# TensorE adds the row maxima to remade packed queries, and ScalarE copies them, in layer 1, batch 1 of an eight-core transformer kernel

## The chip, the cores and the metric

The kernel runs on the 8 cores of one Trainium2 chip. Each core takes two of the 16 sequences (256 tokens of 128 values each) and works alone. Each core has TensorE (matmuls), VectorE, ScalarE, GpSimd and SyncE (which issues DMAs), with separate instruction streams that meet at semaphores. The metric is the time in microseconds (us) of the slowest core; lower is better. Below, "batch 0" and "batch 1" are the two sequences of a core, and "layer 0" and "layer 1" the two attention layers with what follows each.

## The reference

The input x is 16 x 256 x 128 in float32. Four blocks are added to it, each on a layer norm of x:

```
x = x + L0_attn(layernorm(x))   # 16 heads of 8 dimensions, softmax, output product
x = x + L0_ffn(layernorm(x))    # 8 experts 128 -> 512 -> 128, relu, entmax gates
x = x + L1_attn(layernorm(x))   # 16 heads of 8, biases, rotary embedding, softmax
x = x + L1_ffn(layernorm(x))    # 128 -> 384 -> 128, silu(gate) * up, int weights
```

The change touches the softmax of the second attention:

```
scores = einsum('bhtd,bhsd->bhts', q, k) / sqrt(hd)
attn   = softmax(scores, axis=-1)
out    = einsum('bhts,bhsd->bhtd', attn, v)
```

The softmax subtracts each row's maximum before the exponential. The kernel finds those maxima with a first product, and then has the subtraction done inside a second product, through one more row of the packed queries and keys.

## The kernel before, in words

**Packing.** 16 heads are four groups of four. For each group, queries and keys lie in `pack` as a tile of 128 partitions (32 to a head) x 256 tokens: rows with high and low parts of the head's 8 dimensions, and a row that is zero in the queries and -1 in the keys. In layer 1, batch 1 TensorE makes this tile: for each group and side (steps q10 to q13 and k10 to k13) two fp32r matmuls multiply 0/1 matrices `places` with the high and low parts in `qk_parts` (line 680), and ScalarE copies the sum from PSUM to `pack` (line 780, through the helper at line 738).

**One group of attention**, g = 0 to 3:

- score_pair (line 564), twice, two heads each: 4 matmuls from `pack` into two PSUM banks.
- max_of (line 948), twice: VectorE reduces the 128x1024 scores to row maxima, into one column per head of `top`, which is zero elsewhere.
- step m (line 687): TensorE waits for the group's second maximum, transposes the two 128x128 halves of `top` into a PSUM bank, and VectorE adds this to the packed queries in place (line 1091). The product of that row with the key row of -1 is minus the maximum.
- exp_pair (line 577), twice: 4 matmuls with queries and keys swapped, into two banks. The first of a group waits for step m.
- ScalarE takes the exponential of 128x1024 values to `probs` (line 738, "probs"), twice.
- value_group (line 599): 16 matmuls of `val` with `probs`; ScalarE copies the result to `heads_T`.

After the four groups come transposes back (O, line 660), a division by the row sums on VectorE, another transpose (C, line 665), the output product (J, line 671), a layer norm (F) and the feed-forward part (F0 to F2, Fd; lines 705, 708, 714), and the store.

**Order.** Each engine runs a list that is written out by hand: tables give every step of every engine a slot number, and the engine's program loops over the slots. So an engine takes its steps in a fixed order, and a step that waits holds up all behind it. `SINGLE_AT` places the m steps on TensorE, `SCALAR_AT` those of ScalarE, `VECTOR_AT` those of VectorE. The eight PSUM banks are also given by tables, and a step waits until the former user of its bank has released it.

The orders around the change (layer and batch in brackets, p the half of a group):

- TensorE: values of group 2 [1,0]; m10 [1,1]; scores of group 1 p1, group 2 p0, group 2 p1; values of group 3 [1,0]; exps of group 0 p0; m11; O1a [0]; exps of group 0 p1, group 1 p0; O1b [0]; exps of group 1 p1; scores of group 3 p0; m12; values of group 0; scores of group 3 p1; exps of group 2 p0, p1; values of group 1; m13; C1 [0]; two fill-in matmuls; exps of group 3 p0, p1; values of group 2; J1 [0]; a fill-in matmul; values of group 3; O1a, O1b of batch 1.
- VectorE: maximum of group 0 p1; P1v; maximum of group 1 p0; m10; maxima of group 1 p1, group 2 p0; m11; maximum of group 2 p1; four steps of O1 [0]; maximum of group 3 p0; m12; maximum of group 3 p1; m13; J1 [0].
- ScalarE: probs of group 3 [1,0]; heads of group 2 [1,0]; heads of group 3 [1,0]; probs of group 0 p0, p1, group 1 p0, p1; heads of group 0; probs of group 2 p0, p1; C1 [0]; heads of group 1; probs of group 3 p0, p1; heads of groups 2 and 3.

The bank of values of group 3 [1,0] was last used by values of group 2 [1,0], so it waits for ScalarE's copy of that one's heads.

Of the kernel before, what the change touches and what calls it, by code (L numbers as in the profile page):

```python
# [24 lines left out]
F32R = mybir.dt.float32r  # L25
# [10 lines left out]
T = 256  # L36
TC = T // P
# [151 lines left out]
    (1,): [3122, 3278, 3388, 3554, 3798, 3835, 3978, 4120],  # L189
}  # L190

SCALAR_AT = {('P0x', 0): 257, ('P0k', 0): 307, ('P0q', 0): 324, ('P0v', 0): 342, ('q00', 0): 380, ('q01', 0): 392, ('q03', 0): 403,
# [7 lines left out]

VECTOR_AT = {('places', 0, 0): 235, ('places', 0, 1): 284, ('places', 0, 2): 290, ('places', 0, 3): 295, ('places', 0, 4): 301,
# [47 lines left out]
    0, 0, 0, 0, 0, 0, 0, 0, 0, 0]  # L249

PACKED_BY_PE = [(0, 0), (1, 1)]


SLOTS = 8000
# [8 lines left out]
def pair_count(l, b, g, p):  # L263

    return PAIRS * quad_number(l, b, g) + p + 1
# [78 lines left out]
def build(nc, t, out):  # L344
    ctx = ExitStack()
    with ctx:
# [185 lines left out]
        def _(pe):  # L532
# [98 lines left out]
            def single(name, b):  # L631
# [13 lines left out]
                elif name in ("P1q", "P1k"):  # L645
                    if b == 0:
                        pe.wait_ge(S["third_loaded"], 16)
                    for w in range(2):
                        last = mm(o[:, w * T:(w + 1) * T], wqk1[:, int(name == "P1k"), w, :], xT[b][:, :], start=True, stop=True)  # L649
                elif name in ("P0v", "P1v"):  # L650
                    if (name, b) == ("P1v", 0):
                        pe.wait_ge(S["third_loaded"], 16)
                    for c in range(TC):
                        last = mm(o[:, c * P:(c + 1) * P], xT[b][:, c * P:(c + 1) * P], wv[int(name[1])], start=True, stop=True)
                elif kind == "O":
                    l, c = int(name[1]), "ab".index(name[2])
                    for g in (HG - 2, HG - 1):
                        pe.wait_ge(freed(f"V{l}{g}", b), freed_count(f"V{l}{g}", b))
                    for g in range(HG):
                        last = tr(o[:, g * P:(g + 1) * P], heads_T[b][:, g, c * P:(c + 1) * P], ident)  # L660
                elif kind == "C":
                    for c in range(TC):
                        half = f"O{name[1]}{'ab'[c]}"
                        pe.wait_ge(freed(half, b), freed_count(half, b))
                        last = tr(o[:, c * P:(c + 1) * P], heads[b][:, c, :], ident)
                elif kind == "J":
                    l = int(name[1])
                    if l == 0 and b == 0:
                        pe.wait_ge(S["second_loaded"], 16)
                    for c in range(TC):  # L670
                        last = mm(o[:, c * P:(c + 1) * P], headsn_T[b][:, c * P:(c + 1) * P], wo[l], start=True, stop=True)
                elif kind in "qk":

                    l, g = int(name[1]), int(name[2])
                    w = "qk".index(kind)
                    if name in ("q00", "k00"):
                        pe.wait_ge(S["places_made"], sum(len(rows) for rows in PLACES))
                    wait_low(pe, l, b, w)
                    for n in range(2):
                        last = mm(o[:, 0:T], places[:, 2 * w + n, g, :], qk_parts[b][:, 2 * w + n, :].bitcast(F32R), start=(n == 0), stop=(n == 1))  # L680
                elif kind == "m":

                    l, g = int(name[1]), int(name[2])
                    pe.wait_ge(S["max_done"], pair_count(l, b, g, PAIRS - 1))
                    for c in range(TC):
                        half, maxima = o[:, c * P:(c + 1) * P], top[b][:, g, c, :]
                        last = tr(half, maxima, ident)  # L687
                elif name == "R":
                    for c in range(TC):
                        last = mm(o[:, c * E:(c + 1) * E], xT[b][:, c * P:(c + 1) * P], wr, start=True, stop=True)  # L690
                elif name == "GT":
                    pe.wait_ge(S["ent_step"][b], ENT_STEPS)
                    for c in range(TC):
                        last = tr(o[0:E, c * P:(c + 1) * P], gates[b][:, c, :], ident)
                elif name == "B2":
                    for c in range(TC):
                        last = mm(o[:, c * P:(c + 1) * P], gate_T[b][:, c * P:(c + 1) * P], b2, start=True, stop=True)
                elif name in ("F0", "F1", "F2"):
                    c = int(name[1])
                    if b == 0:  # L700
                        pe.wait_ge(S["ffn_made"], 2)

                    pe.wait_ge(S["xF_hi_made"][b], 1)
                    for w in range(2):
                        mm(o[:, w * T:(w + 1) * T], wgu_r[:, w, c, :], xF_hi[b][:, :], start=(w == 0), stop=False)
                    pe.wait_ge(freed("Fx", b), freed_count("Fx", b))
                    for w in range(2):
                        last = mm(o[:, w * T:(w + 1) * T], wgu_r[:, w, c, :], xF_lo[b][:, :], start=False, stop=(w == 1))
                else:

                    for k in range(HC):
                        pe.wait_ge(freed(f"F{k}", b), freed_count(f"F{k}", b))
                        for c in range(TC):
                            last = mm(o[:, c * P:(c + 1) * P], f_hid[b][:, k, c * P:(c + 1) * P], wd[:, k, :],  # L714
                                      start=(k == 0 and c == 0), stop=(k == HC - 1 and c == TC - 1))
# [20 lines left out]
        def _(act):  # L736
# [16 lines left out]
            def single(name, b):  # L753
# [19 lines left out]
                elif name == "P0v":  # L773
                    act.wait_ge(S["val_cleared"][b], 2)
                    ready()
                    f(head_values(val[b]), o[:, 0:TC * P].rearrange("p (h v) -> p h v", v=HD)).then_inc(freed(name, b), 1)
                elif name[0] == "q":

                    ready()
                    f(by_side(int(name[1]), b, 0)[:, int(name[2]), :], o[:, 0:T]).then_inc(freed(name, b), 1)  # L780
# [454 lines left out]
```

## Time and profile before

| | |
|---|---|
| Median of 3 runs | 150.32 us (150.32 to 150.49) |
| The profiled execution's own time | 150.22 us |
| Its span on the slowest core, first to last instruction | 148.4 us |
| Spans of the 8 cores | 148.0 to 148.4 us |
| Busy: TensorE matmuls / VectorE / ScalarE / GpSimd | 95% / 65% / 58% / 24% |

The 1.8 us between the span and the profiled execution's time lie outside the instructions of the core. In the rows, PE is TensorE, PEld its loading of weights, DVE is VectorE, ACT ScalarE and POOL GpSimd. Times are us from the start of the span. A timeline row merges consecutive instructions of one kind ("x4"): its first number is the start of the first, the second the time until the end of the last. Matmuls overlap: a matmul's own duration is near 0.27 us, whatever its shape, while the next can start after less than half of that. So the distance of starts is what a matmul takes of TensorE, and it is (length of the merged row - duration of one) / (count - 1).

### The profile page before, as it was taken

The page shows a single profiled execution, that of the slowest core. Times are in us where ns is not written, and L with a number is a line of the kernel's source. Part 1 is how long each engine was busy: PE and PEld are TensorE (multiplying, and loading weights), DVE is VectorE, ACT ScalarE, POOL GpSimd, SP SyncE. Part 2 cuts the span into 40 slices and gives each one's busy share as a digit, 9 for nine tenths or more (in the row PEclk, how much of TensorE's full clock was granted, in tenths as well). Part 3 has the DMA queues.
Part 4 walks back from the last instruction along what each step waited for, and adds up shares of the span by engine and source line. Part 5 has one row for each costly group of instructions (what it writes and reads, how often), then busy time and mean ns, then how long its engine had stood idle before and what let it go on. Part 6 is the DMA issues. An engine that isn't in the chain of part 4 may idle for free.

```text
span 148.4 us, 3280 instructions; the slowest of 8 cores (148.0 to 148.4 us)
## 1 busy us (share of the span) xinstructions
PE 141.4 (95%) x1254; PEld 108.3 (73%) x1254; DVE 96.8 (65%) x249; ACT 86.0 (58%) x168; POOL 35.2 (24%) x42
## 2 busy tenths in 40 slices
PE   7889999989999999999999999999999999999992
PEld 2277455555899995999998999998467756548392
DVE  6588987795927611463297715815979989536891
ACT  3159969766666495465753453355648859864230
POOL 7487991015180000011650100000220000010100
PEclk9999999999999999999999999999999999999999
DMA  5899649950000000000000060000000000000002
GB/s 81 235 265 280 249 150 129 355 207 0 2 4 0 0 0 4 0 0 4 0 0 4 0 211 3 0 7 0 0 4 0 0 0 4 0 0 4 0 0 71
DMA packets 4350, 8.45 MB, mean 57 GB/s; under 512 B 368, under 2 KB 2672, under 8 KB 4336
## 3 DMA queue, kind: packets, MB, share of 16 engines
q1 hardware_dynamic: 4336, 8.25, 19.2%
q8 instruction: 10, 0.16, 0.5%
q14 instruction: 4, 0.03, 0.1%
HBM read 6.41 MB, written 0.26 MB: 45 GB/s over the span
## 4 chain that ended last, share of the span: by engine, by line
PE 80%; DVE 6%; issue 5%; DMA 3%; ACT 2%; SPq 1%; POOLq 1%; POOL 0%; DVEq 0%; ACTq 0%
PE pair L627 20%; PE pair L599 9%; PE pair L577 7%; PE pair L564 6%; PE pair L611 5%; PE pair L615 5%; PE pair L612 5%; DMA x<-in_x 3%; PE pair L687 3%; PE pair L680 3%; PE pair L587 3%; PE pair L660 2%; PE pair L649 2%; PE pair L714 2%; ACT probs L738 1%
## 5 line engine op out<-in xcount | busy, mean ns | idle before, releaser
L948 DVE TENSOR_REDUCE top<-pair 128x4 f32<-128x1024 f32 x32 | 38.4, 1222 | 5.8 <-PE pair L564 5.7
L738 ACT ACTIVATE hidden<-pair,second 128x256 f32<-128x256 f32 x64 | 27.3, 475 | 23.0 <-PE pair L615 22.3
L738 ACT ACTIVATE probs<-pair 128x1024 f32<-128x1024 f32 x32 | 31.7, 1024 | 6.7 <-PE pair L577 6.4
L627 PE MATMUL pair<-w,hidden 128*128 128x128 f32 x256 | 34.5, 277 | 0.0
L627 PEld LDWEIGHTS pair<-w,hidden 128*128 128x128 f32 x256 | 31.4, 191 | 0.7
L611 PE MATMUL pair<-xM_hi,w_hi 128*128 128x256 f32 x64 | 20.6, 321 | 0.0
L962 DVE SCALAR_TENSOR_TENSOR x<-pair,gates,x 128x128 f32<-128x128 f32 x32 | 9.8, 346 | 14.6 <-PE pair L627 14.2
L615 PE MATMUL pair<-xM_lo,w_hi 128*128 128x256 f32 x64 | 18.1, 282 | 0.0
L612 PE MATMUL pair<-xM_hi,w_lo 128*128 128x256 f32 x64 | 18.0, 282 | 0.0
L599 PE MATMUL pair<-probs,val 128*32 128x256 f32 x256 | 17.0, 385 | 0.3 <-ACT probs L738 0.2
L587 PE MATMUL pair<-warm 128*128 128x512 bf16 x50 | 16.2, 437 | 1.0 <-DVE warm L1123 1.0
L577 PE MATMUL pair<-pack 32*128 32x256 f32 x128 | 14.0, 325 | 0.3
L564 PE MATMUL pair<-pack 32*128 32x256 f32 x128 | 13.7, 323 | 0.5 <-DVE top L948 0.4
L611 PEld LDWEIGHTS pair<-xM_hi,w_hi 128*128 128x128 f32 x64 | 12.2, 190 | 0.5 <-issue 0.4
L577 PEld LDWEIGHTS pair<-pack 32*128 32x128 f32 x128 | 8.6, 183 | 5.3 <-issue 3.5
L564 PEld LDWEIGHTS pair<-pack 32*128 32x128 f32 x128 | 8.7, 183 | 4.9 <-issue 2.3
L612 PEld LDWEIGHTS pair<-xM_hi,w_lo 128*128 128x128 f32 x64 | 12.2, 191 | 0.0
L615 PEld LDWEIGHTS pair<-xM_lo,w_hi 128*128 128x128 f32 x64 | 12.1, 189 | 0.0
L599 PEld LDWEIGHTS pair<-probs,val 128*32 128x32 f32 x256 | 6.7, 109 | 6.1 <-ACT probs L738 1.9
L738 ACT ACTIVATE heads_T<-pair 128x256 f32<-128x256 f32 x16 | 6.2, 387 | 7.4 <-PE pair L599 7.4
L862 POOL TENSOR_TENSOR w_lo<-w,w_hi 128x512 fp32r<-128x512 f32 x8 | 9.9, 1286 | 1.1 <-ACT w_hi L738 1.1
L587 PEld LDWEIGHTS pair<-warm 128*128 128x128 bf16 x50 | 4.9, 109 | 6.5 <-issue 2.9
(117 smaller groups left out, 178.9 us busy)
## 6 DMA issues: line engine op xcount, KB each, us to landing
w<-in_w SPq DMA_DIRECT2D x8, 512.0 KB, 9.4
pack<-qk_parts SPq DMA_DIRECT2D x6, 256.0 KB, 2.7
third<-in_third SPq DMA_DIRECT2D x1, 898.0 KB, 10.1
wgu<-in_wgu SPq DMA_DIRECT2D x1, 384.0 KB, 10.3
first<-in_first SPq DMA_DIRECT2D x1, 256.5 KB, 5.0
x<-in_x SPq DMA_DIRECT2D x2, 128.0 KB, 3.8
out<-x SPq DMA_DIRECT2D x2, 128.0 KB, 1.8
wd<-in_wd SPq DMA_DIRECT2D x1, 192.0 KB, 9.0
```

The source lines that it names most:

```text
L564: last = mm(o[:, j, c, :], rows[:, 2 * g * T + c * P:2 * g * T + (c + 1) * P], rows[:, (2 * g + 1) * T:(2 * g + 2) * T], start=True, stop= ...
L577: last = mm(o[:, j, c, :], rows[:, (2 * g + 1) * T + c * P:(2 * g + 1) * T + (c + 1) * P], rows[:, 2 * g * T:(2 * g + 1) * T], start=True, ...
L587: mm(banks[WORK_BANKS["warm", n][0]][:, :], warm[:, :], warm[:, 0:1].to_broadcast([P, 512]), start=True, stop=True)
L599: last = mm(banks[bank_of(name, b)][32 * j:32 * j + VW, 0:T], val[b][:, (c * H + h) * VH:(c * H + h) * VH + VW], probs[:, quad_number(l, b ...
L611: mm(o, w1_hi[:, w], xM_hi[b][:, :], start=True, stop=False)
L612: mm(o, w1_lo[:, w], xM_hi[b][:, :], start=False, stop=False)
L615: mm(o, w1_hi[:, w], xM_lo[b][:, :], start=False, stop=True).then_inc(S["hidden_ready"], 1)
L627: last = mm(banks[WORK_BANKS["result", b, e][0]][:, tile * P:(tile + 1) * P], hidden[:, (NCH * b + c) % RING, tile * P:(tile + 1) * P], w2 ...
L738: return nc.scalar.activation(dst, src, func, **kw)
L862: g.tensor_tensor(w1_lo[:, cols], w1[:, cols], w1_hi[:, cols].bitcast(F32), ALU.subtract).then_inc(S["w1_lo_made"], 1)
L948: v.tensor_reduce(top[b][:, g, :, columns_of].rearrange("p c j -> p j c"), pair_banks("score", l, b, g, p), AX, ALU.max).then_inc(S["max_d ...
L962: last = v.scalar_tensor_tensor(x2[b][:, half], banks[WORK_BANKS["result", b, e][0]][:, half], gates[b][:, c, e:e + 1], (x1 if e == 0 else ...
```

## The change

In layer 1, batch 1 step m of all four groups is done in another way. TensorE, once it has waited for the maxima, first repeats the two fp32r matmuls that made the packed queries (128x256 each) into the step's bank, and then adds the two halves of `top` by two ordinary matmuls with the identity, which accumulate, in place of two transposes. ScalarE copies the sum over the packed queries, in place of VectorE's addition. The slot numbers of the four steps are the same; on ScalarE this puts m10 ahead of the heads of group 2 [1,0], m11 between probs of group 0 p0 and p1, m12 between the probs of group 1 p1 and the heads of group 0, and m13 between the probs of group 2 p1 and C1 [0].

```diff
+    ('m10', 1): 4772, ('m11', 1): 4880, ('m12', 1): 5027, ('m13', 1): 5127,      (in SCALAR_AT)
-    ('m10', 1, 0): 4772, ('m11', 1, 0): 4880, ('m12', 1, 0): 5027, ('m13', 1, 0): 5127,      (in VECTOR_AT)
 PACKED_BY_PE = [(0, 0), (1, 1)]
+MAXIMA_BY_PE = [(1, 1)]
...
                     pe.wait_ge(S["max_done"], pair_count(l, b, g, PAIRS - 1))
+                    again = (l, b) in MAXIMA_BY_PE
+                    if again:
+                        for n in range(2):
+                            mm(o[:, 0:T], places[:, n, g, :], qk_parts[b][:, n, :].bitcast(F32R), start=(n == 0), stop=False)
                     for c in range(TC):
                         half, maxima = o[:, c * P:(c + 1) * P], top[b][:, g, c, :]
-                        last = tr(half, maxima, ident)
+                        last = mm(half, maxima, ident, start=False, stop=(c == TC - 1)) if again else tr(half, maxima, ident)
...
-                elif name[0] == "q":
+                elif name[0] == "q" or name[0] == "m":

                     ready()
                     f(by_side(int(name[1]), b, 0)[:, int(name[2]), :], o[:, 0:T]).then_inc(freed(name, b), 1)
```

## Rows read from the trace of the kernel before

**Rows 1.** The page: busy time of the engines, and granted TensorE clock by slices.
```profile
PE 141.4 (95%) x1254; PEld 108.3 (73%) x1254; DVE 96.8 (65%) x249; ACT 86.0 (58%) x168; POOL 35.2 (24%) x42
PEclk9999999999999999999999999999999999999999
```

**Rows 2.** Windows: length, then PE, PEld, DVE, ACT, POOL busy (instructions), clock, DMA.
```profile
118.00:128.00 10.00, 9.85 (x128) 5.83 (x124) 9.12 (x14) 7.55 (x10) 0.00 (x0) 1.00 0.01 2
128.00:132.00 4.00, 3.75 (x43) 2.04 (x43) 0.96 (x4) 3.94 (x7) 0.00 (x0) 1.00 0.00 0
```

**Rows 3.** The chain of work that ended last, 108 to 140: start, us, what.
```profile
114.83 0.43 PE pair L680 x2
...
119.32 0.37 PE pair L687 x2
119.68 0.72 PE pair L564 x12
120.40 1.00 PE pair L599 x16
121.40 0.13 issue
...
123.29 0.50 PE pair L577 x4
...
128.19 0.41 PE pair L687 x2
```

**Rows 4.** Timeline, 116 to 138: start, us, engine, line, output and input.
```profile
119.72 0.42 DVE L1091 TENSOR_TENSOR pack<-pack,pair 128x256 fp32r<-128x256 f32 x1 [0.36 <-PE pair L687]
119.73 0.39 ACT L738 ACTIVATE heads_T<-pair 128x256 f32<-128x256 f32 x1
120.16 2.36 DVE L948 TENSOR_REDUCE top<-pair 128x4 f32<-128x1024 f32 x2
...
122.12 1.02 ACT L738 ACTIVATE probs<-pair 128x1024 f32<-128x1024 f32 x1 [0.27 <-PE pair L577]
...
126.82 1.23 DVE L948 TENSOR_REDUCE top<-pair 128x4 f32<-128x1024 f32 x1 [0.25 <-PE pair L564]
...
127.23 1.94 ACT L738 ACTIVATE probs<-pair 128x1024 f32<-128x1024 f32 x2 [0.43 <-PE pair L577]
...
128.64 0.42 DVE L1091 TENSOR_TENSOR pack<-pack,pair 128x256 fp32r<-128x256 f32 x1 [0.59 <-PE pair L687]
...
129.05 0.39 ACT L738 ACTIVATE headsn_T<-pair 128x256 f32<-128x256 f32 x1
129.18 0.34 PEld L577 LDWEIGHTS pair<-pack 32*128 32x128 f32 x8 [0.42 <-DVE pack L1091]
...
129.79 1.94 ACT L738 ACTIVATE probs<-pair 128x1024 f32<-128x1024 f32 x2
...
131.78 1.07 PE L599 MATMUL pair<-probs,val 128*32 128x256 f32 x16 [0.20 <-ACT probs L738]
```

**Rows 5.** The same timeline: a placing pair, plain f32 products, transposes.
```profile
116.42 0.50 PE L680 MATMUL pair<-qk_parts,places 128*128 128x256 f32 x2
...
116.76 0.60 PE L654 MATMUL pair<-third,xT 128*128 128x128 f32 x4
...
122.23 0.60 PE L660 MATMUL pair<-first,heads_T 128*128 128x128 f32 x4
```

**Rows 6.** Timeline, 104 to 117: a wide f32 product, placing matmuls, ScalarE's copies.
```profile
108.26 1.97 PE L649 MATMUL pair<-xT,third 128*128 128x256 f32 x8
...
112.15 1.73 PE L680 MATMUL pair<-qk_parts,places 128*128 128x256 f32 x12 [0.26 <-DVE qk_parts L1120]
...
112.66 1.21 ACT L738 ACTIVATE pack<-pair 128x256 fp32r<-128x256 f32 x4 [0.46 <-PE pair L680]
```

**Rows 7.** Timeline, 70 to 73: fp32r matmuls in the expert stage.
```profile
70.52 0.28 PE L612 MATMUL pair<-xM_hi,w_lo 128*128 128x256 f32 x1
70.63 0.28 PE L615 MATMUL pair<-xM_lo,w_hi 128*128 128x256 f32 x1
```

More of the change, by code:

```diff
@@ L190 @@
 }
-SCALAR_AT = {('P0x', 0): 257, ('P0k', 0): 307, ('P0q', 0): 324, ('P0v', 0): 342, ('q00', 0): 380, ('q01', 0): 392, ('q03', 0): 403,
+SCALAR_AT = {
[1 row of a table added]
     ('k01', 0): 415, ('k03', 0): 431, ('k02', 0): 446, ('w1_hi', 0): 461, ('q02', 0): 483, ('P0x', 1): 495, ('w1_hi', 1): 506,
```

10 rows, old and new, of tables (SCALAR_AT, VECTOR_AT) are left out of this document.

## The prediction, made before the change was timed

> **What bounds the kernel now.** I read the page's busy line first: TensorE is busy for 95% of the span, VectorE for 65%, at the full granted clock, so 2.4 GHz, in every slice [rows 1]. An average over stages does not say what the changed stage is worth, so I then took windows: from 118 to 128 us TensorE is busy for 9.85 of 10 us, but VectorE too is nearly full (9.12) and ScalarE has 2.4 us free; from 128 to 132 us VectorE is idle (0.96 of 4) and ScalarE is full (3.94) [rows 2]. So the change takes work from VectorE just where it is full, and gives some to ScalarE where that is full. The third view, the chain that ended last, decides between them: from 119.3 us to 130.7 us it runs almost wholly over TensorE, step after step of its list, with a pause of 0.13 us at the most, and the transposes of step m (line 687) are links of it [rows 3]. Last I read the timeline around each of the four m steps for what would wait for ScalarE [rows 4].
>
> **The change part by part.** The sum is made against the profiled execution, 150.22 us (span 148.4 and 1.8 outside it). It is 0.1 under the median of the runs, 150.32, which I add at the end.
>
> Added on TensorE, behind the wait for the maxima, are two fp32r matmuls of 128x256 in each of four groups. Twelve such matmuls in a row took 1.73 us, of which the last one is 0.28: (1.73 - 0.28) / 11 = 0.13 us each [rows 6]. In the expert stage matmuls of this kind start 0.11 to 0.12 us apart [rows 7]. A pair ahead of plain products took 116.42 to 116.76, 0.34 us [rows 5], and a pair between products of `pack` has 0.43 us of the chain, at 114.83 [rows 3]; but that last holds a switch between full-height and 32-row matmuls, which step m has already for its transposes. I take 2 x 0.13 = 0.26 us a group, 1.05 us for four; the ends are 0.24 (0.95) and 0.43 (1.7). Nothing covers them: TensorE runs its list in order and is the chain.
>
> Changed on TensorE are two transposes, which become two plain f32 matmuls with 128 columns. The trace has both: four transposes (line 660) take 0.60 us, four plain products of the same shape (line 654) take 0.60 us [rows 5]. So this costs 0, with 8 x 0.13 = 1.0 us as the far end, if they ran like the f32 product with 256 columns, 1.97 us for 8, (1.97 - 0.28) / 7 = 0.24 us each [rows 6], instead of 0.11. A page of the Trainium skill, Perfetto Trace Analysis, section Transposes, wants a logical transpose done as one and not as a standard matmul, and FP8 and Floating Point Precision, section TensorE Precision Notes, has a true FP32 product make 4 passes; 4 x 128 columns at 2.4 GHz would be an estimate of 0.21 us each, by that rule. The two equal rows speak against it, and it stays a rival.
>
> Removed from VectorE are four additions of 0.42 us, 1.7 us together [rows 4]. What they give back depends on what is late next, group by group:
>
> m10: the addition ran from 119.72 to 120.14 and the maximum of the next scores started at 120.16 [rows 4]. These scores stand behind m10 on TensorE (12 matmuls from 119.68 [rows 3]); they were there at about the same time, and now come 0.26 later. So the maximum starts no earlier but some 0.2 us later, and VectorE's 0.42 us turn into idle time. ScalarE: its copy of m10 stands ahead of the heads of group 2 of batch 0, which started at 119.73 and release the bank of the values of group 3, at 120.40 on the chain. m10's sum is there at 119.72 + 0.26 = 119.98. Four copies took 1.21 us and one lasts 0.39, so a copy holds ScalarE for (1.21 - 0.39) / 3 = 0.27 us [rows 6]; the heads start at 120.26 and end at 120.65, and the values start at about 120.7 where TensorE alone would give 120.40 + 0.26 = 120.66. Cost of this wait: near 0.05. The exps of group 0 then come 0.3 to 0.35 later than 121.53. First term: 0.31.
>
> m11: another 0.26. VectorE, with m11's addition gone too, has the second maximum of group 2 about as early as before, and TensorE is later than it. ScalarE takes the copy after the exponential that started at 122.12 and lasts 1.02 [rows 4]: with 0.3 of delay it is done by 123.8, and the exps of group 1, at 123.29 on the chain [rows 3], are due at 123.29 + 0.31 + 0.26 = 123.86. Hidden, just.
>
> m12: 0.26. Its copy waits for ScalarE's exponentials of group 1 and ends some 0.4 us before the exps of group 2 are due; VectorE's addition was not what set the end, since behind it VectorE sat idle for 0.25 us, for want of scores, before the last maximum started at 126.82 [rows 4]. Sum so far 0.83.
>
> m13: this is the one step where the chain leaves TensorE. The maximum ends at 128.05, the transposes start at 128.19 [rows 3], VectorE's addition ran from 128.64 to 129.06 and the exps of group 3 started at 129.18, released by it [rows 4]. Now the sum is there at 128.64 + 0.83 + 0.26 = 129.73. But on ScalarE the exponentials of group 2 stand ahead of the copy: they ran from 127.23 to 129.17, the next instruction started at 129.05 [rows 4], and with 0.83 of delay the copy starts at 129.05 + 0.83 = 129.88 and ends at 130.27. The exps of group 3 start at about 130.4, 1.2 later than 129.18. So m13 costs 0.26 + 0.15 for the queue, less 0.03 since a copy is 0.39 and an addition 0.42: 0.38.
>
> The sum is 0.31 + 0.26 + 0.26 + 0.38 = 1.2 us. Behind it nothing gives it back: ScalarE's last exponentials wait for these exps (129.79), the values of group 3 wait for ScalarE (131.78) [rows 4], and all of batch 1's tail follows; batch 0's output product stands behind the same exps on TensorE. The fill-in matmuls keep their places and are no reserve. 150.22 + 1.2 = 151.4, and against the median 151.5 us.
>
> If the placing matmuls cost nothing, ScalarE would still take m13's copy at 129.05 and release the exps at 129.5 instead of 129.18: +0.3. That is why even a cheap placing pair gives no gain in this sum.
>
> **The rivals.**
>
> *VectorE is the bound from 118 to 128 us.* Then each addition removed moves its maxima forward. For it: 9.12 of 10 us busy, the two maxima in a row from 120.16 [rows 2, 4], and the chain's pause of 0.13 us at 121.40 [rows 3], which may be the wait for the first. Two additions (m10 and m11) lie ahead of the last scores: 2 x 0.42 = 0.8 us, so 150.32 - 0.8 = 149.5. It decides only if those scores reach VectorE before its addition would have ended, that is, if they come less late than 0.42 us and TensorE has slack behind them; the chain shows at most 0.13. Chance 0.08. Perfetto Trace Analysis of the Trainium skill, section Optimizing Scalar/DVE Operations, says that if VectorE is saturated, moving work to ScalarE may make sense; the window's 9.12 us agree with its condition.
>
> *The matmuls hide and only ScalarE's queue is left.* The placing pairs fall into the time in which TensorE switches or waits, and m13's copy adds 0.1 to 0.3: 150.5, with the lower part of it not to be told from no change. For it: the pause at 121.40. Against it: the pair at 116.42 moved what followed by 0.34 [rows 5]. Chance 0.12.
>
> *Placing pairs at their dear end and ScalarE late at every step.* 4 x 0.43 = 1.7, and 0.2 for the copies: 1.9, so 152.2. For it: the pair between products of `pack` [rows 3]; against it: the switch is already paid for. Chance 0.13.
>
> *Plain f32 matmuls cost twice a transpose.* 1.2 + 1.0 = 2.2, so 152.5. Against it the equal rows [rows 5]; chance 0.05. It is also what the page's four passes come to.
>
> **How the numbers follow.** The forecast (151.0 to 151.9) has 0.62. A measurement of this kernel can tell about 0.2% from no change, 0.3 us. Faster takes the first rival, 0.08; same takes half of the second and a little of the forecast's low edge, 0.09; slower the rest, 0.83. The range, 150.4 to 152.2, leaves out the first rival, the last one and half of the third.
>
> **What would show the steps right or wrong.** In the changed profile, VectorE has 4 instructions fewer, ScalarE 4 more, TensorE 8 more matmuls. The exps of group 0 (121.40 + 0.13 = 121.53 before [rows 3]) should stand at about 121.8, those of group 3 (129.18) near 130.4, and the values of group 3 (131.78) near 133.0, and the same 1.2 at the end. VectorE should show idle time ahead of the maximum at 120.16, released by TensorE's scores. The step m should take about 0.26 us longer on TensorE than its 0.37, and the row of the plain f32 matmuls should be as long as that of the transposes. ScalarE's copy of m13 should start without idle time behind the exponentials. I am wrong in the main point if the maxima of groups 1 and 2 come earlier than before, or if the delay at 129.18 is gone by the last store.

## The result, and the profile after

The change makes the kernel slower: the ratio of its runs to those of the kernel before is 1.0118, with a 95% interval of 1.0082 to 1.0155. The medians are 152.5 us (4 runs, 151.93 to 155.27) against 150.41 us. The ratio makes it 1.8 us, of 1.2 to 2.3. I had forecast 1.2 us more, 151.5 us, in a range of 150.4 to 152.2. The sign and the engine that pays were right, the size was too small, one step of the sum was wrong, and so was the path at m13. The ratio leaves out executions in which a core's clock was lower for a time; the profiled one of the changed kernel is such (core 2, between 8 and 20 us), so what follows is read from core 0 (span 149.9 us, clock 1.000) and from a stretch that comes later.

Spans are poor for a comparison of this size, since the time at which the first tokens land differs from core to core by some tenths of a us. I measure a stretch inside the core instead: from the last start of the rotary product (line 649 of before, 652 of after) to the last start of the down product (714, 721). These are the instruction rows of the four lines on core 0 (ns of one instruction as min/median/max, then the first and last start in us), first of before, then of after; "109.8" and "145.4" are last starts.

```profile
L649 PE MATMUL pair<-xT,third x16: 379/379/483, 79.5 to 109.8; 128*128 128x256 f32 x16
L714 PE MATMUL pair<-wd,rope x24: 273/275/377, 142.6 to 145.4; 128*128 128x128 f32 x24
```

```profile
L652 PE MATMUL pair<-xT,third x16: 379/379/483, 78.9 to 109.2; 128*128 128x256 f32 x16
L721 PE MATMUL pair<-wd,rope x24: 273/275/377, 144.0 to 146.8; 128*128 128x128 f32 x24
```

The stretch is 145.4 - 109.8 = 35.6 us before and 146.8 - 109.2 = 37.6 after. It is 35.6 on all eight cores of before and 37.6 on seven cores of after, 37.7 on the eighth. So the change costs 2.0 us there, known to about 0.1. One thing said of the rows does not hold: a matmul's own duration is not the same for every shape, it is 0.27 us for the down product (128 columns) and 0.38 for the rotary product (256 columns).

Core 0 of after came to the changed place 0.68 us earlier than in the profile of before: step m10 starts at 118.64 on its chain and at 119.32 on that of before [rows 3]. Where single starts are compared, 0.68 is to be added to those of after.

The chain that ended last, after, core 0 (start, us, what), to be held against [rows 3]:

```profile
118.64 0.43 PE pair L691 x2
119.07 0.46 PE pair L694 x4
...
119.55 0.39 ACT pack L745
119.94 0.28 ACT heads_T L745
...
120.36 1.07 PE pair L602 x16
121.42 0.43 PE pair L580 x4
121.86 0.43 PE pair L691 x2
...
129.03 0.47 PE pair L691 x2
```

Step m10 was one link of 0.37 us (two transposes); it is now 0.43 + 0.46. Line 694, the plain f32 product with the identity, is there x4, although the code calls it twice. That is the main step I had wrong. Behind it the chain goes over ScalarE's two copies to the values of group 3, as I had it, and later it runs over the last maximum (127.66 in the timeline) to m13.

The timeline after, core 0, to be held against [rows 4]:

```profile
118.57 0.50 PE L691 MATMUL pair<-qk_parts,places 128*128 128x256 f32 x2
118.80 0.53 PEld L694 LDWEIGHTS pair<-first,top 128*128 128x128 f32 x4
118.91 0.60 PE L694 MATMUL pair<-first,top 128*128 128x128 f32 x4
119.44 0.74 PE L567 MATMUL pair<-pack 32*128 32x256 f32 x12
...
119.99 3.49 DVE L955 TENSOR_REDUCE top<-pair 128x4 f32<-128x1024 f32 x3 [1.31 <-PE pair L567]
...
127.66 1.23 DVE L955 TENSOR_REDUCE top<-pair 128x4 f32<-128x1024 f32 x1 [1.09 <-PE pair L567]
...
129.99 0.39 ACT L745 ACTIVATE pack<-pair 128x256 fp32r<-128x256 f32 x1 [0.27 <-PE pair L694]
...
133.13 1.07 PE L602 MATMUL pair<-probs,val 128*32 128x256 f32 x16 [0.23 <-ACT probs L745]
```

The same step in before, core 0:

```profile
119.25 0.44 PE L687 MATMUL pair<-first,top 128*128 128x128 f32 x2
119.61 0.79 PE L564 MATMUL pair<-pack 32*128 32x256 f32 x12
```

Three things are to be seen. Step m10 holds TensorE from 118.57 to 119.44, 0.87 us; before, its transposes were followed by the next scores 0.36 us after they began. That is 0.51 more. VectorE, rid of its addition, stands idle for 1.31 us ahead of the next maxima and 1.09 us ahead of the last, both times for TensorE's scores. ScalarE's copy of m13 at 129.99 waits for TensorE (0.27 us idle), not in a queue. The window from 118 to 128 us says the same of the whole (length, PE, PEld, DVE, ACT, POOL):

```profile
118.00:128.00 10.00, 9.83 (x118) 6.76 (x114) 6.74 (x10) 7.25 (x13) 0.00 (x0) 1.00 0.01 2
```

VectorE went from 9.12 of 10 us to 6.74 [rows 2], while TensorE is as full as before. Three of the removed additions lie in this window, 1.3 us; the rest of the difference is maxima that now lie partly outside it. A full engine was relieved and the kernel got slower.

### The profile page after: what moved, and what is told of

Same layout as the page of the kernel before. It is cut to its first block, busy times and chain, and to the rows that moved or that the text cites. A ratio compares the mean times of both kernels' runs of the same rounds, so it can differ in the third digit from the quotient of the medians.

```text
span 153.5 us, 3305 instructions; the slowest of 8 cores (149.8 to 153.5 us)
## 1 busy us (share of the span) xinstructions
PE 144.7 (94%) x1263; PEld 112.5 (73%) x1270; DVE 95.4 (62%) x245; ACT 87.7 (57%) x172; POOL 35.2 (23%) x42
## 4 chain that ended last, share of the span: by engine, by line
PE 76%; DVE 9%; issue 5%; DMA 3%; ACT 2%; POOL 1%; SPq 1%; POOLq 0%; DVEq 0%; ACTq 0%
PE pair L630 18%; PE pair L602 9%; PE pair L580 6%; PE pair L567 6%; PE pair L614 5%; PE pair L618 5%; PE pair L615 4%; DMA x<-in_x 3%; PE pair L694 3%; PE pair L683 3%; PE pair L590 3%; PE pair L663 2%; PE pair L652 2%; PE pair L721 2%; DVE xn L947 1%
## 5 line engine op out<-in xcount | busy, mean ns | idle before, releaser
L955 DVE TENSOR_REDUCE top<-pair 128x4 f32<-128x1024 f32 x32 | 38.3, 1222 | 9.8 <-PE pair L567 9.7
L590 PE MATMUL pair<-warm 128*128 128x512 bf16 x43 | 13.9, 430 | 1.6 <-DVE warm L1130 1.0
L567 PE MATMUL pair<-pack 32*128 32x256 f32 x128 | 14.4, 341 | 0.0
L580 PE MATMUL pair<-pack 32*128 32x256 f32 x128 | 13.9, 324 | 0.1
L567 PEld LDWEIGHTS pair<-pack 32*128 32x128 f32 x128 | 9.1, 199 | 5.0 <-issue 3.0
L580 PEld LDWEIGHTS pair<-pack 32*128 32x128 f32 x128 | 8.7, 183 | 4.9 <-issue 3.3
```

The lines of the kernel that those rows point to most:

```text
L567: last = mm(o[:, j, c, :], rows[:, 2 * g * T + c * P:2 * g * T + (c + 1) * P], rows[:, (2 * g + 1) * T:(2 * g + 2) * T], start=True, stop= ...
L580: last = mm(o[:, j, c, :], rows[:, (2 * g + 1) * T + c * P:(2 * g + 1) * T + (c + 1) * P], rows[:, 2 * g * T:(2 * g + 1) * T], start=True, ...
L590: mm(banks[WORK_BANKS["warm", n][0]][:, :], warm[:, :], warm[:, 0:1].to_broadcast([P, 512]), start=True, stop=True)
L955: v.tensor_reduce(top[b][:, g, :, columns_of].rearrange("p c j -> p j c"), pair_banks("score", l, b, g, p), AX, ALU.max).then_inc(S["max_d ...
```

## The experiments

All stretches were read as above, on all eight cores; a core differs from the number given by at most 0.1 unless it is said. The ratios are to the kernel before, on the same chip.

**e1: the placing matmuls alone.** Before, with the pair ahead of the transposes, which overwrite what it wrote:

```diff
                     pe.wait_ge(S["max_done"], pair_count(l, b, g, PAIRS - 1))
+                    if (l, b) == (1, 1):
+                        for n in range(2):
+                            mm(o[:, 0:T], places[:, n, g, :], qk_parts[b][:, n, :].bitcast(F32R), start=(n == 0), stop=(n == 1))
```

> The kernel before, with the two placing matmuls put ahead of the transposes in step m of layer 1, batch 1; VectorE still adds (the transposes overwrite what the two matmuls wrote). I measure the stretch from the last start of the rotary key and query product (line 649 of before) to the last start of the down product (line 714): 35.6 us on every core of before, 37.6 us in the changed kernel. Theory T (TensorE's list is the chain, and each us added to it is a us of time): the pair adds 0.23 us a group, so 35.6 + 0.9 = 36.5, ratio near 1.006. Rival V (VectorE is the bound there): nothing is taken from VectorE, and the pair hides, 35.6 to 35.8. Rival A (ScalarE's late copies make the loss): 35.6 to 35.8, since ScalarE copies nothing here.

Measured: 36.7 to 36.8 us, 1.15 more; ratio 1.0101 (1.0035 to 1.0167). The rivals without a cost for TensorE's work fall. The pair is 0.3 us a group and not 0.23 when transposes follow it, as the timeline on core 1 has it:

```profile
118.78 0.51 PE L687 MATMUL pair<-qk_parts,places 128*128 128x256 f32 x2
...
119.44 0.73 PE L564 MATMUL pair<-pack 32*128 32x256 f32 x12
```

119.44 - 118.78 = 0.66 us from the start of step m to the next scores, where it was 0.36.

**e2: the plain products alone.** Before, with:

```diff
-                        last = tr(half, maxima, ident)
+                        last = mm(half, maxima, ident, start=True, stop=True) if (l, b) == (1, 1) else tr(half, maxima, ident)
```

> The kernel before, with the two transposes of step m of layer 1, batch 1 made by plain f32 matmuls with the identity, each on its own and not accumulated; VectorE still adds. Theory P (a plain f32 matmul is issued as two instructions, a transpose as one, so step m grows by two instructions and about 0.27 us): 35.6 + 1.1 = 36.7 for the stretch from the last start of line 649's product to the last start of line 714's, ratio near 1.007. My forecast's step (such a product costs no more than a transpose): 35.6, no change. Rival A (ScalarE): 35.6.

Measured: 36.6 to 36.7 us, 1.05 more; ratio 1.0071 (1.0039 to 1.0102). The timeline on core 1, with the products on line 687:

```profile
120.02 0.71 PE L687 MATMUL pair<-first,top 128*128 128x128 f32 x4
120.66 0.74 PE L564 MATMUL pair<-pack 32*128 32x256 f32 x12
```

Two calls are four instructions, and step m takes 0.64 us in place of 0.36. The forecast's "this costs 0" falls: it costs as much as the pair.

**e3: VectorE makes the copy.** After, with the four steps taken out of `SCALAR_AT` and back into `VECTOR_AT`, and there:

```diff
+                    if (int(name[1]), b) in MAXIMA_BY_PE:
+                        v.tensor_copy(queries, o[:, 0:T]).then_inc(freed(name, b), 1)
+                        return
                     v.tensor_tensor(queries, queries.bitcast(F32), o[:, 0:T], ALU.add).then_inc(freed(name, b), 1)
```

> The changed kernel, with the sum copied by VectorE at its old places, not by ScalarE. Theory T (all of the loss is TensorE's added instructions): 37.5 to 37.6 us in the same stretch, as in the changed kernel, ratio to before 1.012 to 1.013; at most 0.1 comes back where m10's copy no longer stands ahead of the heads that the values of group 3 wait for. Rival A (the loss is ScalarE's queue): half or more of the 2.0 us comes back, 36.6 or less. If my forecast's term for the queue at m13 holds, 0.15 comes back there.

Measured: 37.6 us (37.7 on one core); ratio 1.0132 (1.0091 to 1.0173). Which engine copies makes no difference. The wait at the values of group 3 goes, but a wait for VectorE's maximum takes its place at the next step (core 1):

```profile
121.59 0.50 PE L581 MATMUL pair<-pack 32*128 32x256 f32 x4 [0.18 <-DVE top L956]
```

**e4: the maxima multiplied as fp32r.** After, with `ident_r` a copy of the identity as fp32r, batch 1's maxima (of both layers) written as fp32r, and:

```diff
-                        last = mm(half, maxima, ident, start=False, stop=(c == TC - 1)) if again else tr(half, maxima, ident)
+                        if again:
+                            last = mm(half, maxima.bitcast(F32R), ident_r[:, :], start=False, stop=(c == TC - 1))
```

> The changed kernel, with the maxima and the identity multiplied as fp32r and not as f32 (VectorE writes batch 1's maxima rounded to that type, and copies the identity once at the start, some 0.3 us of its time there). Theory P (the excess over my forecast is the second instruction of each f32 product): step m goes back by two instructions, 0.27 us, four times 1.1, so 37.6 - 1.1 = 36.5 us in the stretch, ratio near 1.006. If fp32r with 128 columns is slow or the excess is elsewhere: 37.4 to 37.6, ratio 1.012.

Measured: 36.6 us on all cores, 1.0 back; ratio 1.0079 (1.0054 to 1.0105). The row of the product on core 0 has eight instructions for eight calls, where the changed kernel has 16 (four in each step m):

```profile
L696 PE MATMUL pair<-ident_r,top x8: 221/250/276, 119.3 to 129.0; 128*128 128x128 f32 x8
```

With e2 this settles the missed step from both sides: put alone into before it costs 1.05, taken out of after it gives 1.0.

**e5: VectorE's additions almost gone, nothing added.**

```diff
+                    cut = slice(0, 2) if (int(name[1]), b) == (1, 1) else slice(0, T)
-                    v.tensor_tensor(queries, queries.bitcast(F32), o[:, 0:T], ALU.add).then_inc(freed(name, b), 1)
+                    v.tensor_tensor(queries[:, cut], queries[:, cut].bitcast(F32), o[:, cut], ALU.add).then_inc(freed(name, b), 1)
```

> The kernel before, with VectorE's addition in step m of layer 1, batch 1 cut to 2 of 256 columns, in all four groups; the other columns' maxima are left out. Nothing is added anywhere: it is the gift of the change without its price. Rival V (VectorE is the bound from 118 to 128 us): the two additions ahead of the last scores come off, 35.6 - 0.8 = 34.8 us in the stretch from the last start of line 649's product to the last start of line 714's. Theory T: TensorE's list is the chain, and at m13, where the exps of group 3 wait for the addition, they come 0.3 us earlier but ScalarE is full until 129.7 us: 35.5 to 35.6, no change.

Measured: 35.6 us on all cores; ratio 0.9995 (0.9981 to 1.0009). The other columns' maxima are not added, so this kernel's output is not that of the reference. The addition shrinks and the idle time behind it grows (core 0, which came to step m10 0.70 us earlier than before, at 118.55 against 119.25):

```profile
119.03 0.16 DVE L1092 TENSOR_TENSOR pack<-pack,pair 128x2 fp32r<-128x2 f32 x1 [0.36 <-PE pair L687]
119.46 2.36 DVE L948 TENSOR_REDUCE top<-pair 128x4 f32<-128x1024 f32 x2 [0.28 <-PE pair L564]
...
127.95 0.16 DVE L1092 TENSOR_TENSOR pack<-pack,pair 128x2 fp32r<-128x2 f32 x1 [0.59 <-PE pair L687]
127.97 0.60 PE L587 MATMUL pair<-warm 128*128 128x512 bf16 x2
...
128.49 0.51 PE L577 MATMUL pair<-pack 32*128 32x256 f32 x8
```

The maximum starts at 119.46 + 0.70 = 120.16, exactly when it did before: TensorE's scores are not there sooner. In before the addition had ended 0.02 us earlier, so that VectorE looked full with no idle time behind the addition. At m13 I had expected the exps of group 3 to come 0.3 us earlier. They did not: 128.49 + 0.70 = 129.19, against 129.18. TensorE was still at two fill-in matmuls (line 587) that stand ahead of them.

This is the run that judges the idea and not its execution: four additions of 0.42 us, of which 0.16 each are left, were worth nothing in an engine that was busy for 91% of the window. The rival on VectorE falls.

**e6: the placing pair ahead of the wait.** After, with:

```diff
-                    pe.wait_ge(S["max_done"], pair_count(l, b, g, PAIRS - 1))
                     again = (l, b) in MAXIMA_BY_PE
                     if again:
                         for n in range(2):
                             mm(o[:, 0:T], places[:, n, g, :], qk_parts[b][:, n, :].bitcast(F32R), start=(n == 0), stop=False)
+                    pe.wait_ge(S["max_done"], pair_count(l, b, g, PAIRS - 1))
```

> The changed kernel, with the two placing matmuls of each group ahead of the wait for the maximum. Only m13 waits for its maximum (TensorE's weight loads idle for 0.6 us before it), so only there does the pair leave the path: 37.6 - 0.23 = 37.4 us in the stretch. If all four maxima were waited for, 36.7; if ScalarE's queue held m13's copy as my forecast had it, no change, 37.6.

Measured: 37.4 us on all cores; ratio 1.0139 (1.0096 to 1.0181), which is too wide to tell it from the changed kernel, 1.0118; the stretch can. As expected, 0.2 comes back: only m13 waits for a maximum.

**e7: two of ScalarE's copies on VectorE.** Before, with C1 of batch 0 and the heads of group 1 of batch 1 taken off ScalarE's list and put behind m13 on VectorE's:

```diff
-    ('m13', 1, 0): 5127, ('J1', 0, 0): 5239,
+    ('m13', 1, 0): 5127, ('C1', 0, 0): 5145, ('H1', 1, 0): 5156, ('J1', 0, 0): 5239,
...
+                    v.tensor_copy(headsn_T[b][:, :], o[:, 0:T]).then_inc(freed(name, b), 1)
...
+                    v.tensor_copy(heads_T[b][:, 1, :], banks[bank_of("V11", b)][:, 0:T]).then_inc(freed("V11", b), 1)
```

> The kernel before, with two copies between ScalarE's exponentials of groups 2 and 3 (C1 of batch 0, heads of group 1 of batch 1) moved to VectorE, which is idle from 129 us. ScalarE is full from 127.2 to 131.7 us. If its work is what sets the last exponential, 2 x 0.27 come back: 35.1 us in the stretch. If the exps of group 3, released by VectorE's addition at 129.06, set it as well (they need 0.6 us from their start at 129.18 until the exponential can start, which is 129.79, the start it has), nothing comes back: 35.5 to 35.6.

Measured: 35.6 us; ratio 1.0001 (0.9983 to 1.0019). ScalarE was full from 127.2 to 131.7 us, but relieving it of these copies gives nothing either, because it then stands idle for TensorE (core 0, which came to step m10 0.17 us earlier than before, at 119.15 on the chain):

```profile
129.63 1.94 ACT L738 ACTIVATE probs<-pair 128x1024 f32<-128x1024 f32 x2 [0.62 <-PE pair L577]
```

129.63 + 0.17 = 129.80, where it was 129.79 [rows 4].

**e8, e9: the change in parts.** Group 3 alone, then groups 0 to 2 alone; the others keep transposes and VectorE's addition, at the old places.

```diff
-                    again = (l, b) in MAXIMA_BY_PE
+                    again = (l, b) in MAXIMA_BY_PE and g in MAXIMA_GROUPS
```

> The change made for group 3 alone; groups 0 to 2 as before. Theory T (each step m grows by 0.51 us of TensorE's time, 0.23 for the placing pair and 0.28 for two more instructions of the f32 products, and nothing else matters): 35.6 + 0.5 = 36.1 us in the stretch. With the queue of ScalarE's copy at m13, that my forecast priced at 0.15, on top and visible once TensorE is not late already: up to 36.2 to 36.3.

> The change made for groups 0 to 2; group 3 as before. Theory T: 35.6 + 3 x 0.51 = 37.1 us in the stretch. If slack of the kernel before takes some of a single group's growth, the two parts add to less than 2.0; if ScalarE's copy at m13 costs by itself, this one is below 37.1 and the one for group 3 above 36.1.

Measured: 36.1 us (ratio 1.0037, 1.002 to 1.0054) and 37.1 us (1.0122, 1.0102 to 1.0142). 0.5 + 1.5 = 2.0: the parts add up, half a us a group, and there is no charge of ScalarE's own at m13. (The ratio of e9 rests on two runs; the eight cores agree within 0.1.)

**e10, e11: m13 in two parts.** The remaining runs sought a version that beats both kernels, at m13, where I had taken the chain to leave TensorE. In e10, from before, a step n13 transposes the first 64 columns of `top` and adds them to 64 partitions, and the first exps of group 3 wait for it alone and stand right behind m13; e11 has e7's copies too.

```diff
+                elif kind == "n":
+                    pe.wait_ge(S["max_done"], pair_count(1, 1, 3, 0))
+                    for c in range(TC):
+                        last = tr(o[0:P // 2, c * P:(c + 1) * P], top[b][:, 3, c, 0:P // 2], ident)
...
+                if (l, b, g) == (1, 1, 3):
+                    half = ("n13", "m13")[p]
+                    pe.wait_ge(freed(half, b), freed_count(half, b))
```

> The kernel before, with m13 of layer 1, batch 1 in two parts: the maxima of heads 0 and 1 are transposed and added (64 partitions) before those of heads 2 and 3 are there, and the first exps of group 3 wait for the first part alone, so they can start near 128.6 and not at 129.18. ScalarE still has two copies between its exponentials: the third exponential can start at 129.05 + 2 x 0.27 = 129.6, not 129.79. 35.6 - 0.2 = 35.4 us in the stretch; 35.6 or more if the added transposes (0.2 us) sit on the path.

> The same split, and the two copies between the exponentials (C1 of batch 0, heads of group 1) on VectorE. Both things that held the third exponential at 129.79, ScalarE's own work and the late exps, are then gone: it starts near 129.2, and the end comes 0.5 to 0.6 us earlier, 35.0 to 35.1 us in the stretch, ratio near 0.996. If TensorE's list (values of group 2, J1, values of group 3) takes over as the bound, 35.3 to 35.4.

Measured: 38.2 to 40.9 us by core for e10 (ratio 1.0339, 1.0288 to 1.0391), 37.3 to 37.4 for e11 (1.0135, 1.0094 to 1.0175). Both expectations missed badly. On core 2 of e11 the third exponential (the first of group 3) started at 129.20; that core's scores behind m10 start at 119.49, 0.19 earlier than those of core 0 of before, so this is 129.39, 0.4 earlier than the 129.79 of before and 0.2 later than expected. But a fill-in matmul between the exps of group 3 took the bank that the first exps now used, and so waited for ScalarE to read it; in e10 ScalarE's two copies stand ahead of that. Core 0 of e10, then of e11:

```profile
130.72 0.61 PE L590 MATMUL pair<-warm 128*128 128x512 bf16 x2 [1.67 <-ACT probs L745]
129.65 0.61 PE L590 MATMUL pair<-warm 128*128 128x512 bf16 x2 [0.81 <-ACT probs L745]
```

**e12: e11 without the fill-in matmuls 31 to 33,** and with the second exps right behind C1.

```diff
-    (1, 1): [4843, 4891, 4911, 4949, 5051, 5056, 5112, 5156],
+    (1, 1): [4843, 4891, 4911, 4949, 5051, 5056, 5112, 5120],
...
-    4234, 5128, 5138, 5231, 5290,      (in WARM_AT)
+    4234, 9001, 9002, 9003, 5290,      (beyond the last slot: never issued)
```

> e11 without what held it: the fill-in matmuls 31 to 33 are left out (the first of them took the bank of the first exps of group 3 and so waited for their exponential), and the second exps of group 3 stand right behind C1. The third exponential should start near 129.2 and the fourth near 130.1, to end at 131.1, not 131.7. TensorE's list is then the bound again: values of group 2 from 129.75, J1 from 130.75, values of group 3 from 131.4 and not 131.78. So 35.6 - 0.35 = 35.2 to 35.3 us in the stretch, ratio 0.998; 35.0 if ScalarE alone were the bound; 35.6 if the tail of batch 0 (J1 and what follows) sets the end.

Measured: 35.9 to 36.0 us; ratio 1.0025 (1.0012 to 1.0039). The timeline on core 1:

```profile
129.93 1.94 ACT L745 ACTIVATE probs<-pair 128x1024 f32<-128x1024 f32 x2 [0.23 <-PE pair L580]
...
132.20 1.07 PE L602 MATMUL pair<-probs,val 128*32 128x256 f32 x16
```

And the chain there:

```profile
119.86 0.37 PE pair L694 x2
...
127.68 0.34 PE pair L687 x2
...
129.02 0.38 PE pair L694 x2
...
130.63 1.00 PE pair L602 x16
131.63 0.66 PE pair L674 x4
```

This core came to step m10 0.54 us later than core 0 of before (119.86 against 119.32), so 0.54 is to be taken off. The exponentials came two in a row from 129.39, 0.4 earlier than before, though 0.2 later than expected. The values of group 3 started at 131.66, 0.1 earlier than before (131.78). And still the kernel is slower: the chain runs through TensorE's list to J1 of batch 0 and its layer norm, and J1 starts at 131.09, 0.37 later than before (130.72, in the rows of the next section). That is all of the loss. Between the end of the values of group 1 (129.02, where m13 follows) and the values of group 2 (130.63) TensorE needs 1.61 us, 1.58 before (128.14 to 129.72), although two fill-in matmuls are gone, and the first part of m13 (0.34 us) comes on top, ahead of them. The parts of m13 and the exps cost more of TensorE's time than they save in waiting. No version beat the kernel before.

## Why the prediction was right or wrong

**What bounds the kernel: right.** I chose TensorE's list over the two engines that the windows show full as well [rows 2, 3]. e5 and e7 took work from VectorE and from ScalarE and left 35.6 us; e1 and e2 put 1.15 and 1.05 us on TensorE and the stretch grew by that.

**The placing pair, 0.26 us a group: nearly right.** In the changed kernel the pair's first weight load stands 0.23 us before that of the next product (118.57, 118.80); in e1, with transposes behind it, it is 0.3. Either way it lies near the value that I took, and inside its bounds or at their edge.

**The plain product, 0 us: wrong, and the main miss.** I read 0.60 us for x4 transposes and 0.60 us for x4 plain f32 matmuls [rows 5] as the same price for the same work. The counts are of instructions: P1v (line 654) has two calls and its row four instructions, while O1a (line 660) has four calls and four. A plain f32 product of 128 columns is two instructions, near 0.14 us a product more than its transpose (0.28 us a group, e2), with two such products a group. The page of before already showed it, in a group of the expert stage:

```profile
L627 PE MATMUL pair<-w,hidden 128*128 128x128 f32 x256 | 34.5, 277 | 0.0
```

The code makes 2 batches x 32 chunks x 2 tiles = 128 calls of it. The profile of after has 16 more weight loads than that of before (1270 against 1254), where I had said 8 more matmuls; its 4 instructions fewer on VectorE and 4 more on ScalarE are as forecast. The rival that I gave 0.05 was the true one for this term: I had put 1.0 us on it, and e2 and e4 measured 1.05 and 1.0. That the price fits is luck, since it came from comparing single instructions of 256 and of 128 columns and not from the second instruction; with 0.38 us for the last of them the same row gives (1.97 - 0.38) / 7 = 0.23, not 0.24. Perfetto Trace Analysis of the Trainium skill, section Transposes, wants a transpose and not a standard matmul, and e2 agrees, 0.64 us against 0.36. FP8 and Floating Point Precision of the Trainium skill, section TensorE Precision Notes, has four passes for such a product, by which the forecast estimated 0.21 us; the trace agrees in length, with two instructions of some 0.11 us ((0.60 - 0.27) / 3 [rows 5]).

**m10, 0.31 us: small by the same term.** Step m grew by 0.51. The values of group 3 stand in the chain at 120.36 + 0.68 = 121.04, 0.64 later than 120.40 [rows 3]: the wait behind ScalarE's two copies, which I priced at 0.05, is there and is 0.13. It does not last, since the pause of 0.13 us at 121.40 is gone: m11 starts at 121.86 + 0.68 = 122.54, 0.51 later than before (122.03, below). e3 shows that a copy on VectorE costs the same.

**m11 and m12, 0.26 us each, hidden on ScalarE and VectorE: right in kind, 0.51 each in size.** e9 adds 1.5 for three groups.

**m13, 0.38 us with 0.15 for ScalarE's queue: wrong in its path.** I had the exps of group 3 released at 129.18 by VectorE's addition, and so, after the change, by ScalarE's copy. The chain of before, core 0, does not pass there:

```profile
122.03 0.37 PE pair L687 x2
...
128.19 0.41 PE pair L687 x2
128.60 0.22 PE pair L665 x2
128.82 0.43 PE pair L587 x2
129.25 0.47 PE pair L577 x5
129.72 1.00 PE pair L599 x16
130.72 0.66 PE pair L671 x4
```

C1 and two fill-in matmuls stand between m13 and the exps, and the addition was over at 129.06, just before they were. In e5 it was over 0.26 us sooner, and the exps did not move. So the fill-in matmuls, which I had called no reserve, cover the addition. In the changed kernel the copy is over at 129.99 + 0.39 = 130.38, and the exps start at 130.53, 0.52 us after the first fill-in matmul (130.01), as in e5 (127.97, 128.49): copy and fill-in matmuls end almost together, and the copy costs nothing of its own. e4 comes nearest to the sizes of my sum, with 0.24 us of TensorE's time added at m10 (0.60 against 0.36; core 1, timelines of ScalarE and of TensorE):

```profile
129.40 0.38 ACT L749 ACTIVATE pack<-pair 128x256 fp32r<-128x256 f32 x1
...
129.44 0.60 PE L591 MATMUL pair<-warm 128*128 128x512 bf16 x2
129.96 0.52 PE L581 MATMUL pair<-pack 32*128 32x256 f32 x8
```

The copy follows the exponential without idle time, as I had it, but it is over at 129.78 and TensorE takes the exps only at 129.96, behind the fill-in matmuls. The stretch was 36.6 us, which is 35.6 and four times 0.24, within 0.1, with nothing for ScalarE. In the changed kernel ScalarE even waits for TensorE at m13, and e6 gets 0.2 us back at this step by having the pair ready before the maximum is.

**Nothing gives it back: right.** The values of group 3 start at 133.13 + 0.68 = 133.81, 2.03 later than 131.78, and the last down product 2.0 later. I named ScalarE's last exponentials first as the carrier of the delay and batch 0's output product second. e12 shows that the second decides: the exponentials came 0.4 us earlier, J1 of batch 0 came 0.37 later, and the stretch grew by 0.3 to 0.4. e7 says nothing on this, as its exponentials did not come earlier.

The sum with the measured terms: 0.5 us a group, four times, 2.0. (e1 and e2 alone add up to 2.2, since the pair takes 0.3 us ahead of transposes and 0.23 ahead of the products.) The forecast, 1.2, was 4 x 0.26 and some 0.2 for ScalarE and the copies; it stands at the lower edge of the measured interval, and the missing term is 4 x 0.28 for the plain products. The charge for a queue that is not there made up a part of it. That the range held is luck as well: 150.32 + 1.8 = 152.1 lies just under its top, 152.2, which had been drawn for dearer placing matmuls and left this term out, and by the stretch's 2.0 us it would lie above. What the fill-in matmuls ahead of the exps of group 3 cost the kernel before was not tested: no run leaves them out and changes nothing else.

## What to carry to other kernels

Busy time says that an engine is full, not that it is waited for: VectorE at 91% of a window had nothing to give (e5). Idle time behind the instruction that goes away is a warning, but its absence proves nothing: behind the addition at m10 there was none, and the scores came at the same moment. Look when the input of the next instruction is ready. And an instruction that is named as a releaser need not be what holds the engine: follow the chain through the steps that stand in between, fill-in matmuls too. Before two rows are compared for a price, divide each count by the calls in the code; a matmul row that has twice the calls is a product in two instructions. When a step is moved in a hand-written order, look through the bank table for every step that is now between the new user of a bank and its release, fill-in matmuls too.

## What the runs showed of the hardware

A TensorE wait of under 2 us can be followed by a lower clock that costs as much again. In e10 TensorE stood idle for 1.67 us near 130 us on every core, and on core 3 its granted clock fell from 1.00 to 0.50, so from 2.4 to 1.2 GHz, and stayed there for some 6.8 us (length, PE, PEld, DVE, ACT, POOL, clock):

```profile
128.00:130.00 2.00, 1.37 (x12) 0.70 (x8) 0.50 (x2) 1.48 (x4) 0.00 (x0) 1.00 0.00 0
130.00:132.00 2.00, 0.96 (x3) 0.14 (x4) 0.00 (x0) 0.98 (x2) 0.00 (x0) 0.70 0.00 0
132.00:134.00 2.00, 2.00 (x18) 1.09 (x20) 0.00 (x0) 1.02 (x1) 0.00 (x0) 0.50 0.00 0
134.00:136.00 2.00, 2.00 (x13) 0.96 (x5) 0.09 (x1) 0.38 (x1) 0.00 (x0) 0.50 0.00 0
136.00:138.00 2.00, 2.00 (x18) 0.71 (x18) 1.24 (x6) 0.00 (x1) 0.58 (x1) 0.60 0.00 0
```

Five more cores had 0.50 for some 3.4 us between 131 and 137 us, while cores 0 and 6 had the same wait and stayed at 1.00; why these were spared is open. Core 3's stretch was 40.9 us, that of the five 39.5 to 39.8, that of core 0 38.3. So of the 5.3 us lost on core 3 the wait and what hangs on it account for about 2.7, and the lower clock for 2.6; on the five it took some 1.3. In e11 the wait was 0.81 us, the cores' mean clocks in the profiled execution were 0.998 to 1.000, and the stretch was alike on all. An fp32r matmul of 128 columns was a single instruction and no dearer than a transpose (e4: step m at m10 took 0.60 us, from 119.04 to 119.64, against 0.66 with transposes in e1).
